# The routers' exponentials of two expert mixtures, moved from ScalarE to GpSimd

## The edit

The exponential of each router leaves ScalarE. GpSimd computes it as e to the power of the lowered logit, with a constant tile of 16 columns filled with e, in a step of its own ahead of the layer norm's step. The step takes both sequences of a lane at once, 128x16 elements. The order lists of all four engines are new, in every stage.

The code:

```diff
@@ -843,6 +836,10 @@
     @st.on_lanes("gpsimd")
     def _(pool, p):
         yield
+        core.wait_load(pool, "const")
+        pool.wait_ge(lowered, p + 1)
+        pool.tensor_tensor(ex[:, p], core.euler.rearrange("p (g e) -> p g e", g=G), ex[:, p], ALU.pow).then_inc(exped, 1)
+        yield
         res.pool_rstd(pool, p)
     @st.on_lanes("tensor")
@@ -897,9 +894,6 @@
             yield
             act.wait_ge(hidden_done[p], c + 1)
             act.activation(sg[0:m, p, c % buffers, :], pg(c, p)[0:m, :], ACT.Silu).then_inc(silu_ready[p], 1)
-            if c == 0:
-                act.wait_ge(lowered, p + 1)
-                act.activation(ex[:, p], ex[:, p], ACT.Exp).then_inc(exped, 1)
     @st.on_lanes("vector")
     def _(dve, p):
@@ -2342,7 +2336,7 @@
     parts = {"mask_h8": p // 8 == c[:, :16], "mask_blk8": p // 8 == c // 8,
              "band": np.where((c <= p) & (c > p - 32), 0, -1e30), "tril": p <= c,
              "mask_blk16": p // 16 == c // 16, "diag_mask": np.where(c[:, :16] <= p, 0, -1e30), "pieces": pieces,
-             "mhalf": np.full((128, 4), -0.5), "iota8": np.broadcast_to(c[:, :8], (128, 8))}
+             "mhalf": np.full((128, 4), -0.5), "euler": np.full((128, 16), np.e), "iota8": np.broadcast_to(c[:, :8], (128, 8))}
     at = 0
     for name, part in parts.items():
         CONSTANTS[name] = (at, at + part.shape[1])
@@ -2359,11 +2353,12 @@
     core.rows = core.sb("w_rows", [PARTS, len(ROWS), D])
     core.load(core.rows[:, 0:1, :], d["rows"][:, 0:1, :], "first", core.first_loads)
     const = core.load_first("const", [P, d["const"].shape[1]], "const")
-    for name in ("mask_h8", "mask_blk8", "band", "tril", "mask_blk16", "diag_mask", "pieces", "mhalf", "iota8"):
+    for name in ("mask_h8", "mask_blk8", "band", "tril", "mask_blk16", "diag_mask", "pieces", "mhalf", "euler", "iota8"):
         core.const[name] = const[:, CONSTANTS[name][0]:CONSTANTS[name][1]]
     core.mask_h8, core.mask_blk8, core.tril = (core.const[k] for k in ("mask_h8", "mask_blk8", "tril"))
     core.mask_blk16, core.diag_mask = (core.const[k] for k in ("mask_blk16", "diag_mask"))
     core.pieces, core.mhalf, core.iota8 = (core.const[k] for k in ("pieces", "mhalf", "iota8"))
+    core.euler = core.const["euler"]
     core.col = lambda name: cols[:, COLS.index(name):COLS.index(name) + 1]
     core.bias_parts, core.pick = core.sb("bias_parts", [PARTS, len(ROWS), D], BF16), core.sb("pick", [PARTS, P], BF16)
     core.ones_sq, core.less_round = core.sb("ones_sq", [P, P]), core.sb("less_round", [P, 1])
```

The order lists, cut to VectorE's and GpSimd's from the end of the L0 cross-attention through the L0 mixture (the lists change elsewhere in the same manner):

```diff
     "gpsimd": """
...
-        ternary*2 l0f0 l1a1 l0f0 l1a0*2 l0f1*2 l1a1 ternary l1x0 ternary l1a0 ternary*3 l1a1 l1a0 l1x0
...
+        l0x0*4 l0a0 l0x0*2 l0a1 l0x1 l0a0 l0x0 l0x1*2 l0a1 l0x0 l0x1 l0x0*3 l0x1 l0x0 l0x1*3 l0f0 l0f1 l0x0
+        l0x1 ternary*7 l0f0 l1a0*2 ternary l0f0 l0f1*2 l1a1*2 ternary*5 l1x1 l1x0 l1a0*2 l1a1 l1x0 l1a1
...
     "vector": """
...
-        l0x1 l0x0 ternary l0x1 l0x0 l0x1 ternary l0x0 l0x1*2 l0x0 ternary l0x1 l0f0 l0x1 l0f0 l0x1 l0f0
-        ternary l0f0*2 l0f1*3 l0f0*2 l0f1 l0x0 l0f1 l0f0*2 ternary l0f1*2 l0f0*2 l0x1 l1a1 l0f0 l1a0 l0f0
-        l0f1*2 l0f0 l1a0 l1a1 l1a0 l0f1*3 l0f0 l0f1*3 l1a1 l1a0*11 l1a1 l1a0*3 l1x0 l1a0 l1x1 l1a1*4 l1a0
...
+        l0x0 l0x1 ternary l0x0*2 l0x1 ternary l0x1*2 l0f0*2 l0x1*2 l0f0 ternary l0f0*2 l0f1*3 l0f0*2 ternary
+        l0f1*2 l0f0*2 l0f1*2 l0f0*3 l1a0 l0f0 l0f1*2 l0f0 l1a0*2 l0f0 l0f1*6 l1a1*3 l1a0*12 l1a1 l1a0*3
...
```

More of the change, by code:

```diff
@@ L130 @@
     "tensor": """
[L131 to L145, removed]
@@ L146 @@
-        l3x2 l3a1 l3x3 l3x2 l3x1 l3x0 l3x1 l3x3*2 l3x2 l3x1 l3x2*2 l3x0 l3x1 l3x3*2 l3x0 l3x2 l3x3 l3x0 l3x1
-        l3x0 l3x1 l3x3 l3x1 l3x2 l3x0 l3x1 l3x2 l3x0 l3x1 l3x2 l3x3 l3x2 l3x3 l3x2 l3x1 l3x3*3 l3f0*2 l3f1
-        l3f2 l3x2 l3f1 l3f3 l3f2 l3f3 l3f0 l3f1 l3f0 l3f2 l3x3 l3f0 l3f1*2 l3f2 l3f3 l3f2 l3f3*2""",
-    "scalar": """
[L150 to L165, removed]
@@ L166 @@
-    "gpsimd": """
-        l0x0*5 l0a0 l0x0 l0x1 l0a0 l0a1 l0x0 l0x1 l0x0 l0x1 l0a1 l0x0 l0x1 l0x0*2 l0x1*3 l0x0*2 l0x1*2
-        ternary*2 l0f0 l1a1 l0f0 l1a0*2 l0f1*2 l1a1 ternary l1x0 ternary l1a0 ternary*3 l1a1 l1a0 l1x0
[L169 to L175, removed]
@@ L176 @@
-    "vector": """
-        constants*3 l0a0 constants l0a0*2 l0a1 l0a0 constants l0a0*2 l0a1 l0a0 constants l0a1 l0x1 l0a0
-        l0a1*2 l0a0 l0a1*2 l0x0 ternary l0x0 ternary l0a1 l0x0 l0a1 l0x0 l0x1 l0x0 l0a0 ternary l0x1*3 l0x0
-        ternary l0x0 ternary l0x1*2 ternary l0x0 l0a1 l0x0 ternary*2 l0x0 ternary l0x1 l0x0*4 l0x1*3 l0x0
-        l0x1 l0x0 ternary l0x1 l0x0 l0x1 ternary l0x0 l0x1*2 l0x0 ternary l0x1 l0f0 l0x1 l0f0 l0x1 l0f0
-        ternary l0f0*2 l0f1*3 l0f0*2 l0f1 l0x0 l0f1 l0f0*2 ternary l0f1*2 l0f0*2 l0x1 l1a1 l0f0 l1a0 l0f0
-        l0f1*2 l0f0 l1a0 l1a1 l1a0 l0f1*3 l0f0 l0f1*3 l1a1 l1a0*11 l1a1 l1a0*3 l1x0 l1a0 l1x1 l1a1*4 l1a0
[L183 to L199, removed]
@@ new lines @@
+        l0a0 l0a1 l0a0 l0a1 l0x0 l0x1 l0a0*4 l0a1 l0x0 l0a1 l0x0 l0a1 l0x1 l0x0*2 l0a1 l0x1 l0x0*2 l0x1*2
+        l0x0 l0x1*2 l0x0*5 l0x1 l0x0 l0x1*4 l0x0*2 l0x1*2 l0x0*5 l0x1*5 l0x0 l0x1 l0x0*4 l0x1 l0x0*4 l0x1*5
+        l0f0 l0x1*4 l0f0*3 l0x0 l0f0 l0f1*3 l0f0*2 l0f1*2 l0x1 ternary*2 l0f0*2 l0f1*2 ternary l0f0*2 l0f1
+        ternary*2 l0f0 l0f1 ternary*3 l0f1 ternary l0f1 l1a0 l0f1 l1a0*3 l1a1 l1a0 l0f0 l0f1 l1a1*2 l1a0
+        l1a1 l1a0 l1a1 l1a0*8 l1a1 l1a0 l1a1*4 l1a0 l1a1*7 l1a0*6 l1a1 l1a0*2 l1a1*5 l1x0 l1a1 l1x0*3 l1x1
@@ new lines @@
+        l1x0 l1x1*2 l1x0*3 l1a1 l1x0 l1x1 l1x0*2 l1x1 l1x0*3 l1x1 l1x0 l1x1*2 l1x0 l1x1*3 l1x0 l1x1*5 l1f0*2
+        l1x1 l1x0*8 l1f1 l1x1*3 l1f1 l1f0 l1x1*5 l1f1 l1f0 l1f1 l1f2*2 l1f3*2 l2a0*2 l1f2 l2a0 l1f2 l1f3
+        l2a0 l1f3 l1f0 l2a0*2 l2x0 l2x1 l2a1*2 l1f1 l2x0 l2a1 l1f2 l2x0 l2a1 l2x0 l1f3 l2a0 l2a1 l2x0 l2a1
+        l2x0 l2x1 l2x0 l2a1 l2x0 l2x1*4 l2x0*8 l2x1*2 l2x0*3 l2x1*3 l2x0*2 l2x1*8 l2x0*3 l2x1*2 l2x0*5
+        l2x1*2 l2x0 l2x1*2 l2x0 l2x1*5 l2f0*4 l2x1 l2f1 l2f0*3 l2f1*3 l2f0 l2f1*2 l2f0*2 l2f1*2 l2f0*7
@@ new lines @@
+        l2f1*6 l2f0*7 l2f1*8 l2f0*8 l2f1*4 l2f0*2 l2f1*6 l3a0 l2f0 l2f1*2 l3a0*2 l2f1 l3a1 l3a0 l3a1 l3a0
+        l3a1 l3a0 l3a1 l3a0 l3a1 l3a0*5 l3a1 l3a0 l3a1 l3a0 l3a1*5 l3a0 l3a1 l3a0 l3a1 l3x0 l3x1 l3x0 l3x1
+        l3a1*2 l3x0*2 l3x1*2 l3x0 l3x1 l3x2 l3x0 l3x2 l3x3*2 l3x1 l3x2*2 l3x0*2 l3x2 l3x1 l3x3*2 l3x1 l3x2
+        l3x3 l3x0*3 l3x2 l3a0 l3x3 l3a1 l3x2 l3x1 l3x0 l3x1 l3x3*2 l3x2*2 l3x1 l3x2 l3x0 l3x1 l3x3*2 l3x0
+        l3x2 l3x3 l3x0 l3x1 l3x0 l3x1 l3x3 l3x1 l3x0 l3x2 l3x1 l3x2 l3x1 l3x2 l3x3 l3x2 l3x3 l3x2 l3x3*3
@@ new lines @@
+        l3f0 l3x0 l3f0 l3f1 l3f2 l3x1 l3x2 l3x3 l3f1 l3f3 l3f2 l3f3 l3f0 l3f1 l3f0 l3f1 l3f2 l3f3 l3f0 l3f2
+        l3f1 l3f2 l3f3*2""",
+    "scalar": """
+        l0a0 l0a1 l0a0 l0a1 l0a0*3 l0x0 l0a1*2 l0x0 l0a0 l0a1 l0x1 l0a1 l0x1 l0x0*3 l0x1 l0x0*2 l0x1 l0x0
+        l0x1*2 l0x0*2 l0x1*2 l0x0*2 l0x1*4 l0x0*9 l0x1*2 l0x0*2 l0x1*7 l0f0 l0x1*2 l0f0*2 l0f1*2 l0f0 l0f1
+        l0f0 ternary l0f1 l0f0*2 ternary*3 l0f1 ternary*4 l0f1 l1a0 l0f1 l1a0*3 l1a1 l1a0*3 l1a1 l1a0*3
+        l1a1*2 l1a0 l1a1 l1a0*6 l1a1 l1x0 l1a0 l1a1*2 l1a0*2 l1a1*3 l1a0 l1a1*4 l1a0*2 l1a1*2 l1a0 l1a1 l1a0
+        l1a1*5 l1a0*5 l1a1 l1a0*3 l1a1 l1a0 l1a1*8 l1x0*2 l1a1 l1x0*2 l1x1 l1x0*2 l1x1 l1x0*5 l1x1*2 l1x0*4
+        l1x1 l1x0 l1x1*2 l1a0 l1a1 l1x0*4 l1x1*8 l1x0 l1x1 l1x0*2 l1x1*4 l1f0*2 l1x1 l1x0*5 l1x1 l1x0*5
+        l1x1*2 l1f1 l1x1 l1f1 l1x1*3 l1f0 l1x1*5 l1f1 l1f0 l1f2*2 l1f3 l2a0 l1f3 l2a0*2 l1f2 l2a0 l1f3 l2a0
+        l2x0 l2x1 l1f1 l2a1*2 l1f2 l1f3 l2a1 l2x0 l2a1*2 l2x1 l2a0 l2x0*8 l2x1 l2x0*2 l2a1 l2x1*6 l2x0 l2x1
+        l2x0 l2x1*2 l2x0*5 l2x1*2 l2x0 l2x1*2 l2x0 l2x1*2 l2x0 l2x1*4 l2f0*3 l2f1 l2f0 l2x0 l2f1*3 l2f0 l2x1
+        l2f0*4 l2f1*4 l2f0*4 l2f1*2 l2f0*2 l2f1*2 l2f0*2 l2f1*2 l2f0 l2f1*3 l3a0 l3a1 l3a0 l3a1 l3a0*4 l2f1
+        l3a1*4 l3a0*2 l3x0 l3x1 l3x0 l3a0 l3x0 l3a1 l3x1*2 l3a1*2 l3x0 l3x1 l3x2 l3x3 l3x2*2 l3x3*2 l3x2
+        l3x0 l3x1 l3x3 l3x0*2 l3x1 l3x0 l3x1 l3x2*2 l3x1 l3x2 l3x3*2 l3x2 l3x3 l3x0 l3x3 l3x0*2 l3x1*2 l3x0
+        l3x1 l3x2 l3x1 l3x2*2 l3x3 l3x2 l3x3*3 l3f0 l3x0 l3f0 l3f1 l3f2 l3f1 l3x1 l3f2 l3f3*2 l3f0 l3x2 l3x3
+        l3f1 l3f2 l3f3 l3f0 l3f1 l3f2 l3f3""",
```

26 lines of the change are left out of this document (added).

## What the kernel has to compute

```python
# L0
scores = jax.nn.softmax(xf @ gate_w.T, axis=-1)
_, idx = jax.lax.top_k(scores, TOP_K)
weights = jnp.take_along_axis(scores, idx, axis=-1) * ROUTE_SCALE
cw = cw.at[jnp.arange(N)[:, None], idx].add(weights)
h = jax.nn.silu(g) * u
routed = jnp.einsum('ned,ne->nd', y, cw)
...
# L2
vals, idx = jax.lax.top_k(route, TOP_K)
gate_k = jax.nn.softmax(vals.astype(jnp.float32), axis=1).astype(x.dtype)
...
act = a * jax.nn.silu(g)
out = out + gates[:, e:e + 1] * (act @ w2[e])
```

## Baseline

| | |
|---|---|
| time, median of 3 runs | 469.49 us (467.95 to 471.63) |
| span of the profiled execution, slowest core (core 2) | 467.5 us |
| TensorE, VectorE, ScalarE, GpSimd busy | 389.0, 334.1, 233.1, 127.2 us |
| 66 to 80 us, in the L0 mixture: TensorE, VectorE, ScalarE busy | 10.62, 11.06, 9.18 of 14.00 us |
| TensorE's waits from 66 to 92 us | 1.8, 1.5, 0.3 and 0.3 us |
| 310 to 350 us, in the L2 mixture: TensorE, VectorE, ScalarE busy | 39.56, 25.04, 12.71 of 40.00 us |
| TensorE's wait for a product of VectorE from 300 to 352 us | 0.3 us |
| granted TensorE clock, mean of core 2 | 0.912 |

### Its profile

The page is one execution under the profiler, slowest core; times in us unless marked ns, Lnnn a source line. Parts: engine busy times, 40 slices in busy tenths (PEclk is TensorE's granted clock), DMA queues, the critical chain, the costliest instruction groups (busy, mean ns, idle before and its releaser), DMA issues.

```text
span 467.5 us, 8369 instructions; the slowest of 8 cores (460.0 to 467.5 us)
## 1 busy us (share of the span) xinstructions
PE 389.0 (83%) x2884; PEld 310.0 (66%) x2884; DVE 334.1 (71%) x955; ACT 233.1 (50%) x660; POOL 127.2 (27%) x223
## 2 busy tenths in 40 slices
...
GB/s 197 247 1 1 66 37 2 0 2 181 3 0 1 2 1 0 86 1 2 38 223 1 1 1 126 146 1 0 181 1 1 1 1 106 0 3 0 1 1 22
DMA packets 10239, 19.75 MB, mean 42 GB/s; under 512 B 2518, under 2 KB 6646, under 8 KB 9686
## 3 DMA queue, kind: packets, MB, share of 16 engines
...
## 4 chain that ended last, share of the span: by engine, by line
PE 58%; DVE 20%; ACT 11%; issue 5%; DMA 2%; POOL 1%; POOLq 1%; ACTq 1%; DVEq 1%; SPq 0%
PE bank L866 5%; PE bank L854 4%; PE bank L855 4%; PE bank L1129 4%; PE bank L1119 4%; PE bank L1216 4%; PE bank L1139 4%; PE bank L615 3%; PE bank L1160 3%; PE bank L1199 3%; PE bank L602 3%; ACT l1a_e L1295 2%; PE bank L632 2%; DMA w_rows<-in_rows 2%; PE bank L1177 2%
## 5 line engine op out<-in xcount | busy, mean ns | idle before, releaser
L899 ACT ACTIVATE l2f_sg<-bank 128x256 f32<-128x256 f32 x32 | 11.6, 382 | 25.7 <-PE bank L855 25.7
L948 DVE TENSOR_TENSOR l2f_h<-l2f_sg,bank 128x256 f32<-128x256 f32 x32 | 12.8, 418 | 15.0 <-ACT l2f_sg L899 14.8
L1295 ACT ACTIVATE l1a_e<-bank,l1a_top 128x128 f32<-128x128 f32 x64 | 18.1, 423 | 4.7 <-DVE l1a_top L1390 4.7
L855 PE MATMUL bank<-l2f_xT,l2f_w_l2f_w 128*128 128x256 f32 x64 | 19.9, 395 | 0.0
L854 PE MATMUL bank<-l2f_xT,l2f_w_l2f_w 128*128 128x256 f32 x64 | 19.7, 391 | 0.0
L866 PEld LDWEIGHTS bank<-l2f_w_l2f_w,l2f_h 128*128 128x128 f32 x128 | 18.3, 195 | 1.9 <-DVE l2f_h L948 0.5
L866 PE MATMUL bank<-l2f_w_l2f_w,l2f_h 128*128 128x128 f32 x128 | 18.8, 279 | 0.4 <-DVE l2f_h L948 0.3
L705 ACT ACTIVATE l2x_e<-l2x_e,l2x_top 128x77 f32<-128x77 f32 x64 | 16.7, 349 | 1.8 <-DVE l2x_top L742 1.7
L1392 DVE TENSOR_TENSOR l3a_w<-bank,w_const 128x512 f32<-128x512 f32 x16 | 10.2, 684 | 9.3 <-PE bank L1160 9.1
L1295 ACT ACTIVATE l1x_e<-bank,l1x_top 128x77 f32<-128x77 f32 x64 | 15.1, 365 | 3.0 <-DVE l1x_top L1390 3.0
L705 ACT ACTIVATE l0x_e<-bank,l0x_top 128x77 f32<-128x77 f32 x64 | 14.6, 357 | 2.9 <-DVE l0x_top L742 2.8
...
## 6 DMA issues: line engine op xcount, KB each, us to landing
...
```

Of the source, the lines that this page charges most:

```text
L855: pe.matmul(pu(c, p)[0:m, :], wu, res.xT[:, p, :], start=True, stop=True).then_inc(hidden_done[p], 1)
L1295: last = act.activation(e[:, p, h, :], scores_in(p, c)[:, h - h0, :], ACT.Exp, bias=top[:, p, h:h + 1])
```

## On the chip

The edit cost 3.2% of the run time.

| | before | after |
|---|---|---|
| time, median | 468.72 us (467.46 to 471.63) | 482.59 us (481.98 to 483.19) |
| ratio, 95% interval | | 1.0324 (1.0274 to 1.0373) |
| span of the profiled execution, core 2 | 467.5 us | 480.2 us |
| granted TensorE clock, mean of core 2 | 0.912 | 0.895 |

A forecast was written before the change was run, and what follows sets the result against it. Two engines were taken to limit the affected stretch in turns. The terms -0.8 - 0.3 + 0.7 gave -0.4 us; with a lean to a small gain from the unpriced lists, 468.0 us was predicted, range 462.5 to 473.0.

The forecast's parts named there:

- The step that failed: New order lists in every stage: not priceable from rows, leaning to a small gain from orders laid out for lighter ScalarE; 468.0 us.
- the way in which it fell: Reordered attention stages: one in-order engine waits a few microseconds more, VectorE's power wait counts fully; about 475 us, slower 0.20.
- 0.8 and 0.3 us of gain: First mixture (L0): 0.8 us for work starting somewhat earlier; second (L2): 0.3 us, its waits for a product.
- 0.7 us of loss: L0's mixture, lane 1: VectorE stands about 1.4 us for GpSimd's power, half of which reaches the end.
- The estimate of the power: GpSimd's power on sixteen elements a partition: about 2.8 us, from 567 ns for one and 147 ns per further, against 0.22 us.
- half of one wait of 1.4 us in lane 1: L0's mixture: 1.4 us from lowering's end at 78.80 to use at 80.17; half of VectorE's wait reaches the end, 0.7 us.
- Elsewhere the lists leave over 2.8 us: Both mixtures except lane 1 of L0: the lists leave more than the power's estimated 2.8 us, so no loss counted.
- The second of TensorE's two waits in L0's mixture: L0's mixture: TensorE waits 1.5 us for the second product of silu and up projection, until VectorE turns to it at 76.60.
- The conclusion drawn from it: L0's second wait: VectorE is busy back to 71.8 with router steps and ternary means, so faster ScalarE does not shorten it.
- The lean to a gain from the lists: All stages: a small, unpriced gain from orders laid out for the lighter ScalarE, within the forecast of 468.0 us.

## Looking back

### Why the prediction of 468.0 us was wrong

**The main cause is the new order lists, above all L1's part of them.** The kernel went from 468.72 to 482.59 us (ratio 1.0324, 1.0274 to 1.0373). With the exponential back on ScalarE and all lists new it took 1.027 times the kernel before (1.0225 to 1.0315); with only L0's lists new, 1.0056. With only L1's lists new it took 1.0264 (1.0203 to 1.0326), of which some 1.0% is a wait at the seam to the old lists that the changed kernel doesn't have. So the 3.2% are, as an estimate whose terms are each uncertain by about 0.5%, 1.6% from L1's lists, 0.6% from L0's and 1.0% from the power on GpSimd (with the old lists it made 1.0096; with the new ones the two ratios above differ by 0.5%). The stretch from L1's cross-attention to L2's self-attention took 98.9 to 101.8 us on every core of every kernel with L1's old lists, and 102.8 to 110.1 on every core with the new ones, as long as the order of L1's steps was not repaired (part 2 below).

**The step that failed** is the one that gave the new lists no price: "I cannot price them from rows; leaning to a small gain". The prediction had named the way in which it fell, lists that make an in-order engine wait in the attention stages, with about 475 us and a chance of 0.20 for slower. The direction was right there and the size too small; the range ended at 473.0. What the lists did has three parts:

1. *Port collisions.* The new GpSimd list puts long instructions beside VectorE's TENSOR_SCALAR with both ends in SBUF. One of 128x512 took 3.49 us instead of 0.49 beside memsets, the residual's pair in L0's attention 2.51 and 1.79 us instead of 0.60 each. This gave most of the 3.5 us of L0's self-attention. Those steps of GpSimd alone, moved in the old lists, cost 0.9% (1.0094, 1.0054 to 1.0133). The Trainium skill, page "SBUF — State Buffer", section "Who interferes with whom", has VectorE and GpSimd share a pair of ports that one of them holds for a whole instruction while the other stands fully; the trace agrees, as each long TENSOR_SCALAR ended about 0.3 us after GpSimd's instruction.
2. *A crossing in L1.* TensorE's list set a step of the MLP ahead of the last transposes of the cross-attention. TensorE stood 1.88 to 2.63 us for it on all eight cores; on five of them the matmuls behind ran at half clock (on the slowest core the 48 took 3.68 and 3.79 us against 1.97 and 2.05), and the stage took 64.5 to 65.5 us instead of 62.4. With the order of these steps put back the stage took 61.9 to 62.6 us on all eight.
3. *The lower clock in L2's self-attention.* The stage took 14.9 us before and 15.7 to 19.7 after. Of the five cores that lost at half clock in L1 four took 15.7 us here, and the three that kept the full clock there took 19.5 to 19.7: the loss changes its place and stays. Without the collisions it took 20.6 us on the slowest core, since TensorE's same 63 records lasted 17.35 us at a granted clock of 0.54 and not 12.37 us at 0.80. Without the crossing it took 19.5 us on the slowest core, at a clock of 0.50. So with the collisions alone taken out the ratio was 1.0279, with the crossing alone taken out 1.0226, with both 1.018 (1.011 to 1.025).

Parts 1 and 2 together are about 1.4 of the 3.2%, by the last ratio (roughly, since the two were measured on different chips). With both taken out, one core of eight went through the stretch in 99.6 us, as before the change, and the other seven in 103.8 to 105.1, with 19.4 to 20.6 us in L2's self-attention. Which difference of L1's lists brings the lower clock on there stays open.

**The mixtures were mis-sized too.** The prediction gave them 0.8 and 0.3 us of gain and 0.7 us of loss, -0.4 us. Measured, they took 0.5 us more on the slowest core and 1.4 to 2.5 us more on the other seven, nearly all in L0's mixture.
- The estimate of the power, 2.8 us for sixteen elements, held: 2.91 us.
- The loss was put at half of one wait of 1.4 us in lane 1. Lane 1 waited 1.83 us; lane 0 waited too, 0.35 us on the slowest core, and the two together 3.0 us on the other seven. "Elsewhere the lists leave over 2.8 us" was right for L2 but for 0.2 us, and short for lane 0. By the median of the eight cores the power made L0's cross-attention and mixture together 2.7 us longer, with the new lists (67.5 to 70.2 us) as with the old (70.3 to 73.0).
- The gain was credited with 1.1 us for both mixtures, although the ten loads that fell to two and the four activations made ScalarE 9.9 us lighter. No kernel shows it: with the old lists and the power, the mixture of L0 took 34.2 us on every core, against 30.6 to 31.5.
- The second of TensorE's two waits in L0's mixture, 1.5 us, was taken for one for the product of silu and up projection. It stands ahead of the matmul on the means that quantize later weights. The conclusion drawn from it, that VectorE's steps and not ScalarE set this moment, stood.
- The lean to a gain from the lists was right for two stages: with the exponential on ScalarE the new lists made L0's cross-attention and mixture 2.8 us shorter. In the changed kernel L0's self-attention lost 3.4 us in the median of the cores, and the stretch from L1's cross-attention to L2's self-attention 7.0.
